# Small inputs packed into two transfers, quantiser loads held until the w_up sums are done, and 64 partial sums added ahead of the last pieces' landing, in an eight-core transformer layer

## The chip, the cores and the metric

The kernel runs on the 8 cores of one Trainium2 chip. Each core takes 1024 of the 8192 rows of the activations and a full copy of the weights, with no exchange between cores. The metric is the device time of the slowest core in microseconds (us). All loads and stores of a core run on its 16 DMA engines.

## The reference, cut to what matters

```python
def ternary_quant(w):
    scale = jnp.mean(jnp.abs(w)) + 1e-8
    q = jnp.clip(jnp.round(w / scale), -1.0, 1.0) * scale
    return w + jax.lax.stop_gradient(q - w)

# x: (2, 4096, 2048)
state = butterfly(x @ W_b_rank @ W_b_state)            # folded into small matrices
x = layernorm(x + state @ W_c_rank @ W_c_model + D_vec * x)
up   = x @ ternary_quant(W_up).T                       # W_up, W_gate: (8192, 2048)
gate = x @ ternary_quant(W_gate).T
x = layernorm(x + (silu(up) * gate) @ ternary_quant(W_down).T)   # W_down: (2048, 8192)
```

The scale of a weight is the mean of its absolute values over all 16.8 million elements. So no element of `W_up` can be quantised before all of `W_up` (64 MB in float32) has been read once and summed, and since it does not fit on the chip, nearly all of it is read again to be quantised.

## The kernel before, in words

Each weight is cut into 64 chunks of 128 x 2048 float32 (1 MB). The work has four stages.

**Stage 1, sums of w_up and the attention part.** SyncE (SP) issues one load after another on its queue: 63 whole chunks of w_up into eight buffers `slot[0..7]` (L204), the eight tiles of `u` among them (L194), then the last chunk in four pieces of 128 x 512 (L206), each with a semaphore `d_l[q]` of its own. ScalarE (ACT) and VectorE (DVE) share the sums of absolute values (L446, L584), one column of `acc_u` (128 x 68) each; the half chunks are L480 and L624, the pieces 0 and 2 are ACT's (L484), 1 and 3 DVE's (L628). Between these sums the eight tiles of `u` go through transposes (L335), the folded low-rank matmuls (L346, L359), the layer norm and the transposes back (L320). Six small inputs are loaded on ACT's queue (L433 to L438): selection matrices, `wcb`, `d_vec`, the identity, `wcm` and `wbf`. The fold (L293 to L308) needs `wcb` and `wcm`; the first transposes need the identity and follow the fold on TensorE (PE).

**Threshold.** When `v_st` and `a_wst` say that all sums are there, PE multiplies `acc_u[:, 0:68]` by ones (L371), which gives the column totals on every partition; DVE adds the 68 columns (L642) and makes three scaled thresholds of the total (L633 to L637). Then DVE quantises the first chunk in four parts (L649, L652) and PE starts on it (L395).

**Stage 2, up, n = 0 to 63.** The order is fixed in the program of each engine. The last eight chunks of the sums are still in `slot[0..7]` and are quantised from there. Chunk n >= 8 is loaded once more by SP into `stq[n % 3]` (L219), quantised by DVE, and used by PE in 32 matmuls of 128 x 512 into `ps[n % 4]`. ACT evicts each with silu (L514). PE may write `ps[n % 4]` only when silu n - 4 has freed it (L385). SP may load chunk n only when chunk n - 3 has been quantised; the first three (n = 8, 9, 10) wait only for the end of the attention part (L214 to L216). Meanwhile ACT reads w_gate and w_down a first time for their sums: `load_sum` (L488) on its own queue into two buffers `sts`, `chunk_sum` (L493), two loads in flight; the next load is issued by ACT itself after each sum. ACT's program has the order written out: two sums, silu 0, two sums, silu 1, and so on up to silu 6; then one sum after each silu (none after 16, 28, 40 and 52). Silu 7 thus stands behind 16 sums.

**Stage 3, gate, n = 64 to 127** is like stage 2 with thresholds from L366; **stage 4, down, n = 128 to 191** accumulates in four blocks (L404), with the second layer norm at the end.

Of the kernel before, what the change touches and what calls it, by code (L numbers as in the profile page):

```python
# [9 lines left out]
AXX = mybir.AxisListType.X  # L10
# [4 lines left out]
D = 2048  # L15
# [8 lines left out]
def build_core():  # L24
    nc = bass.Bass("TRN2", target_bir_lowering=False, dynamic_dma_scratch_size=8192)

    u_in = nc.dram_tensor("u", [T, D], F32, kind="ExternalInput").ap()
    wb_in = nc.dram_tensor("w_b_rank", [128, DC * 64], F32, kind="ExternalInput").ap()
    ax_in = nc.dram_tensor("a_x_sel", [16, 512], F32, kind="ExternalInput").ap()
    wcb_in = nc.dram_tensor("w_c_rank_b_state", [128, 256], F32, kind="ExternalInput").ap()  # L30
    wcm_in = nc.dram_tensor("w_c_model", [128, D // 2], F32, kind="ExternalInput").ap()
    dvec_in = nc.dram_tensor("d_vec", [1, D], F32, kind="ExternalInput").ap()
    wu_in = nc.dram_tensor("w_up", [EC, 128, CH], F32, kind="ExternalInput").ap()
    wg_in = nc.dram_tensor("w_gate", [EC, 128, CH], F32, kind="ExternalInput").ap()
    wd_in = nc.dram_tensor("w_down", [EC, 128, CH], F32, kind="ExternalInput").ap()
    ident_in = nc.dram_tensor("ident", [128, 128], F32, kind="ExternalInput").ap()
    out = nc.dram_tensor("out", [T, D], F32, kind="ExternalOutput").ap()
# [8 lines left out]

    d_ident, d_wb, d_dv = sem("d_ident"), sem("d_wb"), sem("d_dv")
    d_ax, d_wcb, d_wcm = sem("d_ax"), sem("d_wcb"), sem("d_wcm")
    d_u = [sem(f"d_u{t}") for t in range(TT)]
# [21 lines left out]

    ident = EN(nc.sbuf_tensor("ident_s", [128, 128], F32))
    identb = EN(nc.sbuf_tensor("identb", [128, 128], BF16))
# [23 lines left out]
    with ExitStack() as s:  # L97
        dvb = s.enter_context(nc.sbuf_tensor("dvb", [128, D], F32))
        ufm = [s.enter_context(nc.sbuf_tensor(f"ufm{i}", [128, D], BF16)) for i in range(2)]
        sb = [s.enter_context(nc.sbuf_tensor(f"sb{i}", [128, D], BF16)) for i in range(2)]  # L100
        gf = s.enter_context(nc.sbuf_tensor("gf", [64, D], BF16))
        wbq = s.enter_context(nc.sbuf_tensor("wbq", [128, DC * 64], BF16))
        rb = [s.enter_context(nc.sbuf_tensor(f"rb{i}", [64, 128], BF16)) for i in range(2)]
        wbf = s.enter_context(nc.sbuf_tensor("wbf", [128, DC * 64], F32))
        s.enter_context(nc.sbuf_tensor("pad", [128, 2432 + CH - DC * 64], F32))
        junk = s.enter_context(nc.sbuf_tensor("junk", [128, CH], BF16))
# [7 lines left out]
    with ExitStack() as s:  # L114
        axsel_s = s.enter_context(nc.sbuf_tensor("axsel_s", [16, 512], F32))
        dv_s = s.enter_context(nc.sbuf_tensor("dv_s", [1, D], F32))
        a01_s = s.enter_context(nc.sbuf_tensor("a01_s", [16, 32], F32))
        a23_s = s.enter_context(nc.sbuf_tensor("a23_s", [16, 32], F32))
        hi_s = s.enter_context(nc.sbuf_tensor("hi_s", [16, 256], F32))
        lo_s = s.enter_context(nc.sbuf_tensor("lo_s", [16, 256], F32))  # L120
        lox_s = s.enter_context(nc.sbuf_tensor("lox_s", [128, 256], F32))
        m_s = s.enter_context(nc.sbuf_tensor("m_s", [128, 512], F32))
        wcb_s = s.enter_context(nc.sbuf_tensor("wcb_s", [128, 256], F32))
        wcm_s = s.enter_context(nc.sbuf_tensor("wcm_s", [128, D // 2], F32))
        h_s = s.enter_context(nc.sbuf_tensor("h_s", [128, 256], F32))
        g2t_s = s.enter_context(nc.sbuf_tensor("g2t_s", [128, 64], F32))
# [5 lines left out]
    ax_s, sel_s = axsel_s[:, 0:128], axsel_s[:, 128:512]  # L132
    wcr_s, wbsT_s = wcb_s[:, 0:128], wcb_s[:, 128:256]

# [54 lines left out]
    with nc.Block() as block:  # L189

        @block.sync
        def _(e):
# [54 lines left out]
        def _(e):  # L247
            e.memset(ones[:], 1.0).then_inc(p_ones, 1)
            e.wait_ge(d_ident, 16)
            e.tensor_copy(out=identb[:], in_=ident[:]).then_inc(p_idb, 1)  # L250
            e.wait_ge(d_wb, 16)
            e.tensor_copy(out=wbq[:], in_=wbf[:]).then_inc(p_wbq, 1)
            for t in range(TT):
# [16 lines left out]
        def _(e):  # L270
# [20 lines left out]
            for half in range(2):  # L291
                for ch in range(2):
# [9 lines left out]
                     start=False, stop=True).then_inc(t_fold, 1)  # L302
            e.wait_ge(d_wcm, 16)
            for k in range(4):
# [3 lines left out]
                         start=True, stop=True).then_inc(t_fold, 1)  # L308
            e.wait_ge(d_ident, 16)

# [14 lines left out]
            for t in range(TT):  # L325
# [3 lines left out]
                for q in range(4):  # L329
# [3 lines left out]
                    for j in range(4):  # L333
                        c = 4 * q + j
                        tp = e.transpose(ps_u[k % 2][:, 128 * j:128 * (j + 1)],  # L335
                                         slot[8 + t][:, 128 * c:128 * (c + 1)], ident[:])
                        if j == 3:
                            tp.then_inc(t_ut, 1)
# [29 lines left out]

            e.wait_ge(v_st, len(vec) + 3)
            e.wait_ge(a_wst, len(sca) + 3)  # L370
            e.matmul(ps_r[:, 0:68], ones[:], acc_u[:, 0:68], start=True, stop=True).then_inc(t_h, 1)  # L371
            e.wait_ge(a_sT, 2 * TT)
# [59 lines left out]
        def _(e):  # L432
            e.dma_start(out=axsel_s[:], in_=ax_in).then_inc(d_ax, 16)  # L433
            e.dma_start(out=wcb_s[:], in_=wcb_in).then_inc(d_wcb, 16)
            e.dma_start(out=dv_s[:], in_=dvec_in).then_inc(d_dv, 16)
            e.dma_start(out=ident[:], in_=ident_in).then_inc(d_ident, 16)
            e.dma_start(out=wcm_s[:], in_=wcm_in).then_inc(d_wcm, 16)
            e.dma_start(out=wbf[:], in_=wb_in).then_inc(d_wb, 16)  # L438

# [97 lines left out]
        def _(e):  # L537
# [82 lines left out]
            for i in range(6 * TT, EC - 2, 2):  # L620
# [163 lines left out]
```

## Time and profile before

| what | us |
|---|---|
| median of 3 runs (1593.15 to 1594.95) | 1593.63 |
| the profiled execution, device time | 1593.74 |
| its span on the slowest core (core 7) | 1592.2 |
| spans of the 8 cores | 1581.3 to 1592.2 |
| PE busy | 1415.8 (89%) |
| DVE busy | 947.1 (59%) |
| ACT busy | 484.4 (30%) |
| DMA, mean over the span | 270 GB/s |

All rows are of core 7 unless they name another, and all times in them are counted from the start of its span. The page of the profile gives busy times and, in its section 4, the chain of work that ended last, followed back from the last instruction.

### The profile page before, as it was taken

To read this page: it belongs to the slowest core of one execution; us is meant where nothing else is said; L and a number is where in the kernel's file an instruction comes from. 1 tells how busy PE (TensorE), PEld (TensorE's weight loads), DVE (VectorE), ACT (ScalarE), POOL (GpSimd) and SP (SyncE) were. 2 spreads that over 40 slices of the span, in tenths; PEclk is the share of its full clock that TensorE was granted. 3 is DMA by queue.
4 is the path that set the end of the run, shared out by engine and by line. 5 is a ranking of instruction groups with operands and counts; after the bars stand their busy time and mean duration, and the time that the engine had idled before them with its cause. 6 is when DMAs were issued, how large, how long until landed. Compare 5 with 4: busy or idle time off the path is not lost.

```text
span 1592.2 us, 17194 instructions; the slowest of 8 cores (1581.3 to 1592.2 us)
## 1 busy us (share of the span) xinstructions
PE 1415.8 (89%) x6600; PEld 658.0 (41%) x6600; DVE 947.1 (59%) x725; ACT 484.4 (30%) x527; POOL 50.0 (3%) x47
## 2 busy tenths in 40 slices
PE   6433209979999999999999999999999999999997
PEld 3322104434444444444444444444444444444443
DVE  2754536535555555556677667766655655755675
ACT  2655434444444443443333333300011010000104
POOL 1222100000000000000000000000000000000000
PEclk9566559989999999999999999999999999999999
DMA  9999996999999999899999999944545544444545
GB/s 299 342 337 340 339 331 234 292 312 328 330 333 318 320 317 314 306 311 339 335 335 336 339 338 335 340 159 154 175 173 212 192 157 153 159 158 148 197 158 212
DMA packets 63026, 430.22 MB, mean 270 GB/s; under 512 B 6609, under 2 KB 6865, under 8 KB 12001
## 3 DMA queue, kind: packets, MB, share of 16 engines
q1 hardware_dynamic: 42752, 285.23, 51.7%
q10 hardware_dynamic: 19042, 135.51, 25.7%
q0 software_dynamic: 1152, 8.39, 1.2%
q8 instruction: 53, 0.87, 0.2%
q14 instruction: 27, 0.22, 0.1%
HBM read 412.33 MB, written 16.78 MB: 270 GB/s over the span
## 4 chain that ended last, share of the span: by engine, by line
PE 80%; DMA 16%; ACT 2%; DVE 1%; issue 1%; SPq 0%; ACTq 0%; DVEq 0%
PE ps L395 51%; PE ps L404 28%; DMA slot<-w_up 6%; DMA slot<-u 5%; DMA sts<-w_gate 5%; ACT sts L493 1%; PE ps_u L335 1%; DVE acc_u L584 0%; ACT slot L446 0%; DVE bnst L601 0%; PE ps_r L346 0%; SPq L204 0%; DVE slot L597 0%; PE ps_s L320 0%; DVE z L658 0%
## 5 line engine op out<-in xcount | busy, mean ns | idle before, releaser
L395 PE MATMUL ps<-s_fm,tern 128*128 128x512 bf16 x4096 | 889.2, 380 | 11.5 <-ACT hid L514 9.5
L395 PEld LDWEIGHTS ps<-s_fm,tern 128*128 128x128 bf16 x4096 | 401.6, 98 | 498.1 <-issue 18.5
L649 DVE TENSOR_SCALAR tern<-stq,hc 128x2048 bf16<-128x2048 f32 x180 | 231.6, 1287 | 468.9 <-PE ps L395 319.4
L652 DVE SCALAR_TENSOR_TENSOR tern<-stq,hc,tern 128x2048 bf16<-128x2048 f32 x180 | 423.2, 2351 | 19.5 <-DVE tern L649 0.9
L404 PE MATMUL ps<-tern,hid 128*128 128x512 bf16 x1920 | 414.7, 379 | 0.0
L493 ACT ACTIVATE sts<-sts 128x2048 f32<-128x2048 f32 x128 | 244.4, 1910 | 324.3 <-DMA sts<-w_down 215.9
L404 PEld LDWEIGHTS ps<-tern,hid 128*128 128x128 bf16 x1920 | 187.8, 98 | 226.8 <-issue 0.5
L523 ACT ACTIVATE z<-z,nmr,rstd 128x512 f32<-128x512 f32 x32 | 23.0, 800 | 442.4 <-DMA z<-z_scr 442.4
L514 ACT ACTIVATE hid<-ps,hc 128x1024 bf16<-128x1024 f32 x64 | 71.2, 1114 | 148.0 <-PE ps L395 134.9
L335 PE MATMUL ps_u<-ident_s,slot 128*128 128x128 f32 x128 | 30.7, 421 | 74.7 <-DMA slot<-u 69.0
L446 ACT ACTIVATE slot<-slot 128x2048 f32<-128x2048 f32 x37 | 70.6, 1912 | 53.0 <-DMA slot<-w_up 52.9
L690 DVE SCALAR_TENSOR_TENSOR hid<-ps,hc,hid 128x1024 bf16<-128x1024 f32 x64 | 81.8, 1277 | 0.0
L584 DVE TENSOR_REDUCE acc_u<-slot 128x1 f32<-128x2048 f32 x22 | 50.2, 2281 | 27.4 <-DMA slot<-w_up 27.4
L335 PEld LDWEIGHTS ps_u<-ident_s,slot 128*128 128x128 f32 x128 | 24.5, 221 | 81.9 <-issue 81.4
L371 PE MATMUL ps_r<-acc_u,ones 128*128 128x68 f32 x2 | 0.7, 437 | 53.3 <-DVE acc_u L628 53.3
L258 POOL TENSOR_TENSOR slot<-slot,dvb 128x512 f32<-128x512 f32 x32 | 40.5, 1296 | 105.1 <-PE ps_u L335 105.1
L592 DVE CAST rb<-ps_r 64x128 bf16<-64x128 f32 x8 | 2.3, 283 | 48.9 <-PE ps_r L346 48.9
L404 PE MATMUL ps<-ternx,hid 128*128 128x512 bf16 x128 | 27.8, 379 | 0.0
L597 DVE TENSOR_TENSOR slot<-slot,ps_y 128x512 f32<-128x512 f32 x32 | 20.6, 683 | 9.6 <-PE ps_y L359 8.5
L658 DVE SCALAR_TENSOR_TENSOR z<-ps,hc,z 128x512 f32<-128x512 f32 x32 | 22.1, 744 | 6.8 <-PE ps L404 6.8
L464 ACT CAST ufm<-ps_u 128x512 bf16<-128x512 f32 x32 | 18.5, 586 | 24.6 <-PE ps_u L335 24.5
L493 ACT ACTIVATION_READ_ACCUMULATOR sts<-sts 128x1 f32 x128 | 24.0, 187 | 0.0
(82 smaller groups left out, 293.6 us busy)
## 6 DMA issues: line engine op xcount, KB each, us to landing
sts<-w_gate ACTq DMA_DIRECT2D x64, 1024.0 KB, 10.6
sts<-w_down ACTq DMA_DIRECT2D x64, 1024.0 KB, 9.2
stq<-w_gate SPq DMA_DIRECT2D x64, 1024.0 KB, 9.4
stq<-w_down SPq DMA_DIRECT2D x64, 1024.0 KB, 5.5
slot<-w_up SPq DMA_DIRECT2D x63, 1024.0 KB, 22.7
stq<-w_up SPq DMA_DIRECT2D x56, 1024.0 KB, 11.4
slot<-u SPq DMA_DIRECT2D x8, 1024.0 KB, 27.5
z_scr<-slot POOLq DMA_DIRECT2D x8, 1024.0 KB, 14.1
```

The costliest lines, as they stand in the source:

```text
L258: e.tensor_tensor(out=slot[8 + t][:, 512 * q:512 * (q + 1)], in0=slot[8 + t][:, 512 * q:512 * (q + 1)], in1=dvb[:, 512 * q:512 * (q + 1)], ...
L335: tp = e.transpose(ps_u[k % 2][:, 128 * j:128 * (j + 1)], slot[8 + t][:, 128 * c:128 * (c + 1)], ident[:])
L395: mm = e.matmul(pp[:, 512 * h:512 * (h + 1)], tern[n % 3][:, 128 * c:128 * (c + 1)], s_fm[:, T * c + 512 * h:T * c + 512 * (h + 1)], start ...
L404: mm = e.matmul(ps[t // 2][:, 512 * (t % 2):512 * (t % 2 + 1)], hid[:, T * (4 * g + k) + 128 * t:T * (4 * g + k) + 128 * (t + 1)], tern_of ...
L446: e.activation(out=(w if i < EC - RES else junk)[:], in_=w[:], func=AF.Abs, accum_out=acc_u[:, i:i + 1]).then_inc(a_wst, 1)
L493: e.activation(out=sts[j % 2][:], in_=sts[j % 2][:], func=AF.Abs, accum_out=acc_s[:, j:j + 1]).then_inc(a_st, 1)
L514: e.activation(out=hid[:, T * n:T * (n + 1)], in_=ps[n % 4][:], func=AF.Silu, scale=col(0, 2)).then_inc(a_silu, 1)
L523: e.activation(out=zb[b][:, 512 * t:512 * (t + 1)], in_=zb[b][:, 512 * t:512 * (t + 1)], func=AF.Identity, scale=rstd1[:, t:t + 1], bias=n ...
L584: e.tensor_reduce(out=acc_u[:, i:i + 1], in_=slot[i % 8][:], axis=AXX, op=ALU.add, apply_absolute_value=True).then_inc(v_st, 1)
L649: e.tensor_scalar(out=dst[:, lo:hi], in0=src[:, lo:hi], scalar1=col(m, 1), scalar2=None, op0=ALU.is_lt).then_inc(v_qa, 1)
L652: e.scalar_tensor_tensor(out=dst[:, lo:hi], in0=src[:, lo:hi], scalar=col(m, 0), in1=dst[:, lo:hi], op0=ALU.is_gt, op1=ALU.subtract).then_ ...
L690: e.scalar_tensor_tensor(out=hid[:, T * i:T * (i + 1)], in0=ps[i % 4][:], scalar=col(1, 2), in1=hid[:, T * i:T * (i + 1)], op0=ALU.mult, o ...
```

## The change

1. `ident`, `wcr` and `wbs_t` become one input of 128 x 384 (`wcbi_s`), and `w_c_model` and `w_b_rank` another of 128 x 2048 (`wmb_s`). The loads on ACT's queue go from six to four. The fold on PE and the cast of `wbf` on GpSimd (POOL) both wait for the larger one.
2. SP waits for all sums of w_up before it issues the first load to be quantised (n = 8).
3. DVE adds the 64 columns that don't belong to the last four pieces into `accr[:, 0:1]` right behind the half chunk. PE multiplies that column and the four columns of the pieces by ones and accumulates all five in one PSUM column; DVE takes the thresholds from there, with no sum over 68 columns.

```diff
             for n in range(RES, 3 * EC):
                 if n == RES:
+                    e.wait_ge(v_st, len(vec) + 3)
+                    e.wait_ge(a_wst, len(sca) + 3)
                     e.wait_ge(t_y, 4 * TT)
...
-            e.wait_ge(d_ident, 16)
-            e.tensor_copy(out=identb[:], in_=ident[:]).then_inc(p_idb, 1)
-            e.wait_ge(d_wb, 16)
-            e.tensor_copy(out=wbq[:], in_=wbf[:]).then_inc(p_wbq, 1)
+            e.wait_ge(d_wcb, 16)
+            e.tensor_copy(out=identb[:], in_=ident).then_inc(p_idb, 1)
+            e.wait_ge(d_wmb, 16)
+            e.tensor_copy(out=wbq[:], in_=wbf).then_inc(p_wbq, 1)
...
-            e.wait_ge(d_wcm, 16)
+            e.wait_ge(d_wmb, 16)
...
-            e.wait_ge(v_st, len(vec) + 3)
-            e.wait_ge(a_wst, len(sca) + 3)
-            e.matmul(ps_r[:, 0:68], ones[:], acc_u[:, 0:68], start=True, stop=True).then_inc(t_h, 1)
+            e.wait_ge(v_red, 1)
+            e.matmul(ps_r[:, 0:1], ones[:], accr[:, 0:1], start=True, stop=False)
+            for q in range(4):
+                if q % 2:
+                    e.wait_ge(v_st, len(vec) + 2 + q // 2)
+                else:
+                    e.wait_ge(a_wst, len(sca) + 2 + q // 2)
+                mm = e.matmul(ps_r[:, 0:1], ones[:], acc_u[:, 64 + q:65 + q], start=False, stop=(q == 3))
+            mm.then_inc(t_h, 1)
...
             e.dma_start(out=axsel_s[:], in_=ax_in).then_inc(d_ax, 16)
-            e.dma_start(out=wcb_s[:], in_=wcb_in).then_inc(d_wcb, 16)
+            e.dma_start(out=wcbi_s[:], in_=wcb_in).then_inc(d_wcb, 16)
             e.dma_start(out=dv_s[:], in_=dvec_in).then_inc(d_dv, 16)
-            e.dma_start(out=ident[:], in_=ident_in).then_inc(d_ident, 16)
-            e.dma_start(out=wcm_s[:], in_=wcm_in).then_inc(d_wcm, 16)
-            e.dma_start(out=wbf[:], in_=wb_in).then_inc(d_wb, 16)
+            e.dma_start(out=wmb_s[:], in_=wmb_in).then_inc(d_wmb, 16)
...
+            e.wait_ge(v_st, len(vec) + 1)
+            e.wait_ge(a_wst, len(sca) + 1)
+            e.tensor_reduce(out=accr[:, 0:1], in_=acc_u[:, 0:64], axis=AXX, op=ALU.add).then_inc(v_red, 1)
             for q in (1, 3):
                 e.wait_ge(d_l[q], 16)
...
             e.wait_ge(t_h, 1)
-            e.tensor_reduce(out=accr[:, 0:1], in_=ps_r[:, 0:68], axis=AXX, op=ALU.add).then_inc(v_red, 1)
-            e.wait_ge(v_red, 1)
-            threshold(0, accr)
+            threshold(0, ps_r)
```

## Rows read from the trace of the kernel before

**Rows 1.** The cores: span and mean granted TensorE clock.
```profile
core 4: 1581.3 us, clock 0.946
...
core 7: 1592.2 us, clock 0.942
```

**Rows 2.** The chain that ended last, in order of time: start us, us, what.
```profile
28.44 29.30 DMA slot<-u
...
237.03 16.39 DMA sts<-w_gate
...
330.14 354.84 PE ps L395 x1632
```

**Rows 3.** DMA from 0 to 234.4 us, then to 238.83 us with SP's queue.
```profile
DMA packets 11509, 77.75 MB, mean 332 GB/s; under 512 B 1283, under 2 KB 1539, under 8 KB 2301
...
DMA packets 11716, 79.13 MB, mean 331 GB/s; under 512 B 1305, under 2 KB 1561, under 8 KB 2345
...
q1 hardware_dynamic: 11095, 77.72, 96.5%
```

**Rows 4.** DMA, 230 to 290 us in 40 slices; then ACT's sum loads, median to landing.
```profile
GB/s 340 388 382 332 288 309 333 311 306 333 339 213 87 33 98 426 208 71 279 339 22 44 289 421 421 224 0 131 322 426 431 87 22 273 399 300 360 60 82 339
...
sts<-w_gate ACTq DMA_DIRECT2D x12, 1024.0 KB, 6.6
```

**Rows 5.** Timeline, 235 to 241 us: start, us, engine, line, operation [idle before, releaser].
```profile
235.65 0.69 DVE L628 TENSOR_REDUCE acc_u<-slot 128x1 f32<-128x512 f32 x1 [1.50 <-DMA slot<-w_up]
...
236.66 1.01 ACTq L488 DMA_DIRECT2D sts<-w_gate  x2
...
238.83 0.69 DVE L628 TENSOR_REDUCE acc_u<-slot 128x1 f32<-128x512 f32 x1 [2.49 <-DMA slot<-w_up]
239.73 0.50 PEld L371 LDWEIGHTS ps_r<-acc_u,ones 128*128 128x128 f32 x2 [53.56 <-issue]
...
240.54 0.23 DVE L642 TENSOR_REDUCE accr<-ps_r 128x1 f32<-128x68 f32 x1 [1.03 <-PE ps_r L371]
240.88 0.15 DVE L633 TENSOR_SCALAR hc<-accr 128x1 f32<-128x1 f32 x1
```

**Rows 6.** Timeline of core 6, the same two piece sums of DVE.
```profile
232.72 0.69 DVE L628 TENSOR_REDUCE acc_u<-slot 128x1 f32<-128x512 f32 x1 [1.26 <-DMA slot<-w_up]
...
234.05 0.69 DVE L628 TENSOR_REDUCE acc_u<-slot 128x1 f32<-128x512 f32 x1 [0.64 <-DMA slot<-w_up]
```

**Rows 7.** Timeline, the one-column total of w_gate and its threshold.
```profile
684.60 0.41 PEld L366 LDWEIGHTS ps<-accr,ones 128*128 128x128 f32 x2
...
685.20 0.16 DVE L633 TENSOR_SCALAR hc<-ps 128x1 f32<-128x1 f32 x1 [3.28 <-PE ps L366]
```

**Rows 8.** Timeline, SP's loads to be quantised, and DVE behind the eleventh chunk's matmuls.
```profile
216.60 8.12 SPq L219 DMA_DIRECT2D stq<-w_up  x3
...
289.84 54.06 SPq L219 DMA_DIRECT2D stq<-w_up  x7
...
339.75 1.28 DVE L649 TENSOR_SCALAR tern<-stq,hc 128x2048 bf16<-128x2048 f32 x1 [14.33 <-PE ps L395]
```

**Rows 9.** Waits, 195 to 420 us (total us, times, longest): core 7, then core 4.
```profile
PE ps L395 <- ACT hid L514: 9.5, 2, 8.6
...
PE ps L395 <- ACT hid L514: 0.5, 2, 0.2
```

**Rows 10.** ACT's queue q10 (packets, MB, share), from 0 to 290, then to 328.5 us.
```profile
q10 hardware_dynamic: 2127, 12.40, 12.5%
...
q10 hardware_dynamic: 2992, 18.70, 17.0%
```

**Rows 11.** Busy us by engine, 260 to 270 us; last three: PE clock, DMA share, GB/s.
```profile
260.00:270.00 10.00, 10.00 (x49) 4.47 (x46) 5.78 (x3) 6.22 (x8) 0.00 (x0) 1.00 0.56 213
```

**Rows 12.** Timeline, the last step of the fold and the cast of wbf.
```profile
24.55 6.51 PE L306 MATMUL ps_f<-wcm_s,g2t_s 64*64 64x512 f32 x8 [0.47 <-DVE g2t_s L576]
...
27.41 1.04 POOL L252 CAST wbq<-wbf 128x1024 bf16<-128x1024 f32 x1 [9.57 <-DMA wbf<-w_b_rank]
```

More of the change, by code:

```diff
@@ L27, in build_core @@
     u_in = nc.dram_tensor("u", [T, D], F32, kind="ExternalInput").ap()
-    wb_in = nc.dram_tensor("w_b_rank", [128, DC * 64], F32, kind="ExternalInput").ap()
+    wmb_in = nc.dram_tensor("w_c_model_b_rank", [128, 2048], F32, kind="ExternalInput").ap()
     ax_in = nc.dram_tensor("a_x_sel", [16, 512], F32, kind="ExternalInput").ap()
-    wcb_in = nc.dram_tensor("w_c_rank_b_state", [128, 256], F32, kind="ExternalInput").ap()
-    wcm_in = nc.dram_tensor("w_c_model", [128, D // 2], F32, kind="ExternalInput").ap()
+    wcb_in = nc.dram_tensor("w_c_rank_b_state_ident", [128, 384], F32, kind="ExternalInput").ap()
     dvec_in = nc.dram_tensor("d_vec", [1, D], F32, kind="ExternalInput").ap()
@@ L35, in build_core @@
     wd_in = nc.dram_tensor("w_down", [EC, 128, CH], F32, kind="ExternalInput").ap()
-    ident_in = nc.dram_tensor("ident", [128, 128], F32, kind="ExternalInput").ap()
     out = nc.dram_tensor("out", [T, D], F32, kind="ExternalOutput").ap()
@@ L44, in sem @@
         return EN(nc.semaphore(name))
-    d_ident, d_wb, d_dv = sem("d_ident"), sem("d_wb"), sem("d_dv")
-    d_ax, d_wcb, d_wcm = sem("d_ax"), sem("d_wcb"), sem("d_wcm")
+    d_dv, d_ax, d_wcb, d_wmb = sem("d_dv"), sem("d_ax"), sem("d_wcb"), sem("d_wmb")
     d_u = [sem(f"d_u{t}") for t in range(TT)]
@@ L69, in build_core @@
     p_ones, p_idb, p_wbq, p_z = sem("p_ones"), sem("p_idb"), sem("p_wbq"), sem("p_z")
-    ident = EN(nc.sbuf_tensor("ident_s", [128, 128], F32))
     identb = EN(nc.sbuf_tensor("identb", [128, 128], BF16))
@@ L103, in build_core @@
         rb = [s.enter_context(nc.sbuf_tensor(f"rb{i}", [64, 128], BF16)) for i in range(2)]
-        wbf = s.enter_context(nc.sbuf_tensor("wbf", [128, DC * 64], F32))
-        s.enter_context(nc.sbuf_tensor("pad", [128, 2432 + CH - DC * 64], F32))
+        wcbi_s = s.enter_context(nc.sbuf_tensor("wcbi_s", [128, 384], F32))
+        s.enter_context(nc.sbuf_tensor("pad", [128, 2432 + CH - 384], F32))
         junk = s.enter_context(nc.sbuf_tensor("junk", [128, CH], BF16))
@@ L122, in build_core @@
         m_s = s.enter_context(nc.sbuf_tensor("m_s", [128, 512], F32))
-        wcb_s = s.enter_context(nc.sbuf_tensor("wcb_s", [128, 256], F32))
-        wcm_s = s.enter_context(nc.sbuf_tensor("wcm_s", [128, D // 2], F32))
+        wmb_s = s.enter_context(nc.sbuf_tensor("wmb_s", [128, 2048], F32))
         h_s = s.enter_context(nc.sbuf_tensor("h_s", [128, 256], F32))
@@ L132, in build_core @@
     ax_s, sel_s = axsel_s[:, 0:128], axsel_s[:, 128:512]
-    wcr_s, wbsT_s = wcb_s[:, 0:128], wcb_s[:, 128:256]
+    wcr_s, wbsT_s = wcbi_s[:, 0:128], wcbi_s[:, 128:256]
+    ident = wcbi_s[:, 256:384]
+    wcm_s, wbf = wmb_s[:, 0:1024], wmb_s[:, 1024:2048]
     with ExitStack() as s:
@@ L308, in _ @@
                          start=True, stop=True).then_inc(t_fold, 1)
-            e.wait_ge(d_ident, 16)
             def s_transposes(t):
@@ L335, in _ @@
                         tp = e.transpose(ps_u[k % 2][:, 128 * j:128 * (j + 1)],
-                                         slot[8 + t][:, 128 * c:128 * (c + 1)], ident[:])
+                                         slot[8 + t][:, 128 * c:128 * (c + 1)], ident)
                         if j == 3:
@@ L767 @@
     common = {
-        "w_b_rank": np.ascontiguousarray(by_partition(np.asarray(L0_attn_W_b_rank, np.float32))),
         "a_x_sel": np.ascontiguousarray(np.concatenate([ax.reshape(16, 128), _SEL], 1)),
-        "w_c_rank_b_state": np.ascontiguousarray(np.concatenate([wcr, by_partition(wbs_t)], 1)),
-        "w_c_model": np.ascontiguousarray(np.asarray(L0_attn_W_c_model, np.float32).reshape(64, 2, D // 2)
-                                          .transpose(1, 0, 2).reshape(128, D // 2)),
+        "w_c_rank_b_state_ident": np.ascontiguousarray(
+            np.concatenate([wcr, by_partition(wbs_t), np.eye(128, dtype=np.float32)], 1)),
+        "w_c_model_b_rank": np.ascontiguousarray(np.concatenate([
+            np.asarray(L0_attn_W_c_model, np.float32).reshape(64, 2, D // 2).transpose(1, 0, 2).reshape(128, D // 2),
+            by_partition(np.asarray(L0_attn_W_b_rank, np.float32))], 1)),
         "d_vec": np.ascontiguousarray(np.asarray(L0_attn_D_vec, np.float32).reshape(1, D)),
@@ L776 @@
         "w_down": wd,
-        "ident": np.eye(128, dtype=np.float32),
     }
```

## The prediction

> **What bounds the kernel now.** I read the cores first. Core 7 has the longest span, 1592.2 us, and core 4 the shortest, 1581.3 [rows 1]; the program is the same on both, so some 11 us lie in waits that differ between them. Then the chain that ended last. It has three parts. Up to about 240 us it runs over loads of w_up and u; from 237.03 over ACT's loads of w_gate for its sums; from 330.14 to the end over matmuls without a gap [rows 2]. So two stretches can be shortened: the time until all of w_up has landed and is summed, and the stretch from there to 330.14, in which the chain isn't PE's but that of ACT's sum loads. The waits say why: PE waited 9.5 us on core 7 for ACT's silu, 8.6 of it at once, and 0.5 us on core 4 [rows 9]. ACT's order is fixed, and silu 7 stands behind 16 sums, each behind its load.
>
> PE's second wait ends at 330.14. The chunk after it takes until 339.75, when DVE's wait for it ends [rows 8], 9.6 us; the other 50 chunks' worth of the 1632 matmuls take (354.84 - 9.6) / 50 = 6.90 us each [rows 2]. So the wait also costs 2.7 us of slower matmuls behind it. 9.5 and 2.7 less PE's 0.5 on core 4 make 11.7, about the whole difference of the two spans.
>
> **Part 1, the loads held back: which transfers they stand before.** SP issues the loads of chunks 8, 9 and 10 at 216.60, right behind the pieces [rows 8]. The needed data (64 chunks and 8 tiles of u, 72 x 1.0486) are 75.50 MB, but SP's queue has moved 77.72 MB by 238.83, when the last piece is at hand [rows 3]. So 2.22 MB of the held loads went before it. The packets of 2 KB are the pieces': the difference of "under 8 KB" and "under 2 KB" is 762 at 234.4 and 784 at 238.83, so 22 of their 512 packets were left at 234.4, 0.05 MB, and they took 4.4 us while 1.38 - 0.05 = 1.33 MB of other data went by. The pieces' end is a straggling tail on few of the 16 DMA engines, while the others already work on the held loads.
>
> *Landing of the last piece.* With the others idle, the tail can be shorter. Lower bound: nothing, if the stragglers are slow by themselves. Upper bound: the queue's best slice is 431 GB/s [rows 4], 27 GB/s for one engine, so that 22 packets on one engine take 1.7 us and not 4.4, a gain of 2.7; and if the 0.89 MB (2.22 - 1.33) of held loads that were through at 234.4 had also taken bandwidth from the pieces, at 332 GB/s 2.7 more, 5.4 in all. I take 1.8: between DVE's two pieces lie 3.18 us on core 7 [rows 5], but 1.33 on core 6 [rows 6], whose tail was short.
>
> The Trainium skill, DMA: Bandwidth & Descriptors, section Queues, rings and completion order, says that each DMA engine takes a queue's descriptors in the order of its ring. By that rule a held load never stood before a piece on the same engine, only beside it in the memory system. Rows 3 can't decide it, as they don't tell engines apart. The landing term would be near zero by it, and the sum below 1.8 more.
>
> *ACT's sum loads.* ACT issues the first two at 236.66 [rows 5]; the second lands 16.4 us later [rows 2], where the median of such a load in this stretch is 6.6 [rows 4]. In front of them are the tail and the held loads. With these held until about 238, the pair has the engines nearly to itself. Alone it would be 9.8 us ahead, but the three held loads (3.15 MB, 9.5 us at 332 GB/s) then fall beside the next sum loads. There is room: the slices after 246.5 us go down to 33 and 0 GB/s [rows 4], and from 260 to 270 the DMA share is 0.56 [rows 11]. I take a lead of 6 us for ACT's chain; bounds are 0 (all idle room lost again) and 9.8.
>
> From the issue of chunk 11 at 289.84 [rows 8] the DMA engines serve both streams. That issue hangs on PE's pace and comes 2.3 us earlier (below), at 287.5. By the lead, ACT's queue is then where it was at 293.5: 12.40 MB at 290 [rows 10] and 3.5 us more at the 213 GB/s of the stretch [rows 11], 13.15 MB. For silu 7 it needs what it had at 328.5, 18.70 MB. The remaining 5.55 MB at the pace of before, (18.70 - 12.40) / 38.5 = 0.164 MB per us, take 33.8 us, to 321.3; the same 1.6 us as before from 328.5 to 330.14 make 323. So PE resumes at 323 and not at 330.14: 7.1 us. Its own work would let it start at 330.14 - 9.5 - 2.3 = 318.3, so a wait of 4.7 us stays. Of the 2.7 us of slow matmuls behind it I take back 1 (0 to 2.7, the wait is shorter but does not go).
>
> *What the wait of SP holds back.* Behind it on SP's queue stand only the loads of chunks 8 and later. They are first read when chunk 8 is quantised, shortly before 289.84, since SP's issue at that time waits for just that. Issued at about 238, they have 45 us: nothing.
>
> **Part 2, the threshold.** Before: DVE's last sum ends at 238.83 + 0.69 = 239.52, the first threshold starts at 240.88 [rows 5], 1.36 us. After: PE's weight load starts 0.21 behind the sum as before (239.73), and from the weight load of a one-column total to its threshold lie 685.20 - 684.60 = 0.60 us [rows 7], with PE's slower clock here some 0.1 more, 0.9 in all. Gain 0.5 (0.3 to 0.7). The new sum over 64 columns takes about the 0.23 of the one over 68 (L642) [rows 5] and lies in DVE's wait of 1.50 us ahead of its first piece; without this cover it would cost 0.23. The first four one-column matmuls run while PE has nothing to do.
>
> PE's start on chunk 0 so comes 1.8 + 0.5 = 2.3 us earlier. This alone gives nothing at the end on core 7, as long as silu 7 sets the resumption; it is inside the 7.1 us.
>
> **Part 3, the small inputs.** Same bytes, two issues fewer on ACT's queue, and DMA is saturated either way, so no gain (0 to 0.3 us). A cost: the last step of the fold starts at 24.55 on `wcm`, but the larger transfer is complete only when `wbf` is, at 27.41 [rows 12]. The fold and the first transposes come 2.9 us later. The tiles of u behind it are late by no more than that, while the load of u issued at 28.44 lands 29.3 us later [rows 2]: that much is queued before it, so the DMA engines don't run dry. Cost nothing; if the cover were gone, 2.9.
>
> **The sum**, against the profiled execution: 1593.74 - 7.1 (PE resumes earlier) - 1.0 (slow matmuls) = 1585.6. The other cores have shorter waits and would stay below core 7. That execution is 0.1 above the median of the runs, so I give **1585.5 us**.
>
> **The rivals.**
> *The wait of PE goes altogether.* If the lead is 9 us or more, or the landing gains 4, PE loses neither the 9.5 nor the 2.7, and starts 2.3 earlier: 1593.74 - 14.5 = 1579.2. For it: core 4 has almost no such wait. Against: both streams are on saturated engines from 290 us. Chance 0.14.
>
> *The tail is the straggling engines' own.* If the engines with the 22 packets were already at their own limit, nothing lands earlier, the sum loads are issued 1.8 later than I forecast, and all behind them: 1585.5 + 1.8 = 1587.3. For it: 44 KB in 4.4 us can be the pace of one slow engine. Against: core 6's short tail [rows 6]. Chance 0.18. The ring order of the Trainium skill's page stands behind this case.
>
> *The wait moves to a later silu*, as the three loads are paid back between 300 and 400 us, where little is idle: half of the gain, 1589.5. Chance 0.07.
>
> *The held loads only change places.* The lead is used up in 240 to 255 us, when three held and two sum loads go at once, and silu 7 comes only by the earlier issue of the sum loads (1.8) ahead, or not at all: 1591.9 to 1593.7. The point is whether the idle slices behind 246.5 us can be filled. Chance 0.17. That the change doesn't do what it says belongs here: if no engine idles or gives way, it is 1593.2.
>
> *Slower.* The 2.22 MB that went before 238.83 now go in the stretch in which ACT's chain ends last. If they push the sum loads back one for one, 2.22 MB at 332 GB/s are 6.7 us, silu 7 comes so much later, and the time is 1600.4; with half of it, 1597. It decides from where the DMA share between 245 and 290 us is full. Against: 0.56 of before. Chance 0.06.
>
> **How the numbers follow.** My forecast has 0.38 (its own range, from the bounds of lead and landing, 1581 to 1589.5). A measurement here can tell about 0.2%, 3.2 us, from no change. Faster by more: 0.38 + 0.18 + 0.14 + 0.07 = 0.77. Within: 0.17. Slower: 0.06. The range takes in the first rival's lower end and most of the third: 1579 to 1592.5, which leaves out some 0.15.
>
> **What would show it.** SP's queue at the end of the last piece has moved 75.5 MB; DVE's last piece sum starts near 237 on core 7; the first two sum loads land within 8 us; weight load to threshold is 0.7; silu 7 starts near 321.5 and PE's waits on silu total under 5 us on every core; the DMA share of 250 to 270 us rises. I am wrong if the first sum loads still take 12 us or more, if PE's wait stays at 9 us, or if another core becomes the longest by a wait of its own.

## The result and the profile after

| | before | after |
|---|---|---|
| median of nine runs each on the same chip | 1594.95 us | 1599.08 us |
| after / before, 95% interval | | 1.0022 [1.0013, 1.0032] |
| profiled execution, device time | 1593.74 us | 1600.54 us |
| its span on the slowest core | 1592.2 (core 7) | 1599.0 (cores 2 and 3) |
| PE's waits on core 7, 195 to 420 us | 9.5 us | 13.2 us |

The ratio and its interval leave out executions in which the cores of one die, or of both, ran at a lower granted clock (two of the nine of before, at 1760 and 1765 us); the medians of the table are of all. The change makes the kernel slower by 0.22%. I had forecast 1585.5 us with a range up to 1592.5; 1599.08 is far outside, and it is the case with the least chance, "Slower" (1597 to 1600.4).

The page of after, its first line, the shares of the chain by engine, and the group of PE's matmuls with what it waited for:

```profile
span 1599.0 us, 17213 instructions; the slowest of 8 cores (1590.4 to 1599.0 us)
...
PE 80%; DMA 16%; ACT 2%; issue 1%; DVE 1%; ACTq 0%; SPq 0%; DVEq 0%
...
L399 PE MATMUL ps<-s_fm,tern 128*128 128x512 bf16 x4096 | 891.6, 381 | 14.6 <-ACT hid L516 13.0
```

The waits of PE for ACT, 13.0 us of 14.6 on the slowest core, have the place of those in [rows 9]. The cores (compare [rows 1]):

```profile
core 2: 1599.0 us, clock 0.942
...
core 4: 1590.7 us, clock 0.945
...
core 7: 1595.0 us, clock 0.941
```

Core 4 had 0.5 us of waits on silu in [rows 9] and is 9.4 us longer now; its waits (total, times, longest) from 195 to 420 us, and then those of core 7:

```profile
PE ps L399 <- ACT hid L516: 8.6, 1, 8.6
PE ps L399 <- DVE tern L655: 1.6, 1, 1.6
```

```profile
PE ps L399 <- ACT hid L516: 7.7, 1, 7.7
PE ps L399 <- DVE tern L655: 5.5, 2, 3.9
```

The long waits now lie on core 4 too: PE's waits are 10.8 us in the mean of the 8 cores, against 5.2 before. The chain of after on core 7 (start, us, what), beside [rows 2]:

```profile
238.31 13.12 DMA sts<-w_gate
...
253.59 11.00 DMA sts<-w_gate
...
314.78 14.29 DMA sts<-w_gate
329.15 2.01 ACT sts L495 x2
```

The second sum load lands after 13.12 us, where it was 16.39, but the next in the chain takes another 11.00. The end of the w_up sums and ACT's first sums in the timeline of core 7:

```profile
237.18 0.22 DVE L630 TENSOR_REDUCE accr<-acc_u 128x1 f32<-128x64 f32 x1 [0.18 <-DVE acc_u L626]
...
238.47 0.69 DVE L633 TENSOR_REDUCE acc_u<-slot 128x1 f32<-128x512 f32 x1 [0.48 <-DMA slot<-w_up]
...
239.46 2.32 SPq L218 DMA_DIRECT2D stq<-w_up  x3
...
239.97 0.16 DVE L638 TENSOR_SCALAR hc<-ps_r 128x1 f32<-128x1 f32 x1 [0.81 <-PE ps_r L374]
...
245.03 1.91 ACT L495 ACTIVATE sts<-sts 128x2048 f32<-128x2048 f32 x1 [6.52 <-DMA sts<-w_gate]
...
264.67 1.91 ACT L495 ACTIVATE sts<-sts 128x2048 f32<-128x2048 f32 x1 [3.03 <-DMA sts<-w_gate]
```

The held loads are issued at 239.46, 0.30 us behind the last sum (238.47 + 0.69 = 239.16). Up to there DMA has done this on core 7:

```profile
DMA packets 11133, 76.91 MB, mean 322 GB/s; under 512 B 1249, under 2 KB 1377, under 8 KB 1905
...
q1 hardware_dynamic: 10800, 75.50, 94.6%
```

SP's queue has moved the 75.50 MB of needed data and nothing more; in [rows 3] it was 77.72. All queues together are at 76.91 MB, against 79.13 at 238.83 before: 2.2 MB have not been moved. The windows show where (us, busy us of PE, PE's weight loads, DVE, ACT and POOL; last PE's granted clock, DMA share, GB/s):

```profile
236.00:240.00 4.00, 2.31 (x10) 2.26 (x10) 2.53 (x5) 2.31 (x6) 0.00 (x0) 0.50 0.03 12
240.00:250.00 10.00, 8.54 (x31) 3.47 (x32) 9.36 (x14) 2.00 (x2) 0.00 (x0) 0.72 0.97 282
250.00:260.00 10.00, 10.00 (x48) 4.55 (x47) 8.56 (x6) 4.76 (x5) 0.00 (x0) 1.00 0.99 323
260.00:270.00 10.00, 10.00 (x48) 4.51 (x46) 4.94 (x3) 5.54 (x6) 0.00 (x0) 1.00 0.87 302
```

From 236 to 240 us the engines stand nearly still (12 GB/s), and from 240 to 260 they are full, where [rows 11] and the slices of [rows 4] had room.

### The profile page after: what moved, and what is told of

It reads as the page before. It is cut to its first block, busy times and chain, and to the rows that moved or that the text cites. A ratio compares the mean times of both kernels' runs of the same rounds, so it can differ in the third digit from the quotient of the medians.

```text
span 1599.0 us, 17213 instructions; the slowest of 8 cores (1590.4 to 1599.0 us)
## 1 busy us (share of the span) xinstructions
PE 1416.9 (89%) x6608; PEld 658.1 (41%) x6608; DVE 946.8 (59%) x725; ACT 486.9 (30%) x527; POOL 49.5 (3%) x47
## 4 chain that ended last, share of the span: by engine, by line
PE 80%; DMA 16%; ACT 2%; issue 1%; DVE 1%; ACTq 0%; SPq 0%; DVEq 0%
PE ps L399 51%; PE ps L408 27%; DMA slot<-w_up 10%; DMA sts<-w_gate 5%; ACT sts L495 1%; ACT slot L448 1%; DMA dv_s<-d_vec 1%; PE ps_u L275 0%; PE ps_f L305 0%; PE ps_u L333 0%; PE ps_r L344 0%; ACT s_fm L454 0%; DVE bnst L603 0%; PE ps_r L292 0%; DVE z L661 0%
## 5 line engine op out<-in xcount | busy, mean ns | idle before, releaser
L399 PE MATMUL ps<-s_fm,tern 128*128 128x512 bf16 x4096 | 891.6, 381 | 14.6 <-ACT hid L516 13.0
L333 PE MATMUL ps_u<-wcbi_s,slot 128*128 128x128 f32 x128 | 30.4, 417 | 78.9 <-DMA slot<-u 74.0
L333 PEld LDWEIGHTS ps_u<-wcbi_s,slot 128*128 128x128 f32 x128 | 24.1, 218 | 86.0 <-issue 85.3
```

The source lines that it names most:

```text
L333: tp = e.transpose(ps_u[k % 2][:, 128 * j:128 * (j + 1)], slot[8 + t][:, 128 * c:128 * (c + 1)], ident)
L399: mm = e.matmul(pp[:, 512 * h:512 * (h + 1)], tern[n % 3][:, 128 * c:128 * (c + 1)], s_fm[:, T * c + 512 * h:T * c + 512 * (h + 1)], start ...
```

## The experiments

From the profiled execution of each kernel I read the same events on all 8 cores in the timelines; the table has their means (starts in us, except the end of the last w_up sum). "Waits" is what PE waits for silu and quantised chunks between 260 and 700 us. The last column is not from the profiled execution alone: it is the mean span of the 8 cores over all executions that the ratio uses (83 for before, 5 to 11 for the others).

| kernel | after / before | last w_up sum | PE, chunk 0 | 1st, 2nd, 4th sum | silu 7 | waits | mean span | of all |
|---|---|---|---|---|---|---|---|---|
| before | 1 | 237.8 | 240.8 | 247.4, 251.7, 259.8 | 320.6 | 5.2 | 1585.3 | 1590.7 |
| the change | 1.0022 [1.0013, 1.0032] | 238.6 | 241.0 | 243.5, 249.5, 263.7 | 330.0 | 10.8 | 1594.4 | 1594.0 |
| hold only | 1.0019 [1.0010, 1.0028] | 238.3 | 241.2 | 243.3, 249.8, 263.6 | 330.1 | 10.7 | 1594.2 | 1593.1 |
| threshold only | 1.0019 [0.9999, 1.0039] | 240.9 | 243.3 | 250.3, 254.6, 262.2 | 325.5 | 6.2 | 1590.4 | 1591.6 |
| small inputs only | 0.9996 [0.9985, 1.0007] | 240.2 | 243.1 | 249.9, 253.8, 262.3 | 325.0 | 6.4 | 1589.4 | 1589.8 |
| change, no hold | 1.0007 [0.9996, 1.0017] | 240.5 | 242.9 | 250.2, 253.8, 262.1 | 326.8 | 7.5 | 1591.6 | 1591.5 |
| later hold | 1.0021 [1.0010, 1.0032] | 238.3 | 241.3 | 243.4, 246.6, 255.5 | 330.3 | 11.2 | 1593.8 | 1595.0 |
| sums behind pieces | 0.9970 [0.9958, 0.9982] | 241.0 | 244.0 | 243.7, 247.0, 260.7 | 321.0 | 3.1 | 1586.5 | 1586.7 |
| the same and hold | 0.9983 [0.9973, 0.9993] | 239.9 | 242.8 | 242.0, 244.5, 261.0 | 322.2 | 4.9 | 1588.0 | 1588.1 |
| fewer early sums | 0.9957 [0.9941, 0.9973] | 240.4 | 243.3 | 250.0, 254.1, 262.4 | 311.3 | 1.6 | 1584.2 | 1584.6 |
| change, fewer sums | 0.9980 [0.9953, 1.0006] | 238.3 | 240.7 | 243.1, 249.2, 263.2 | 314.5 | 3.5 | 1584.9 | 1586.7 |
| no hold, fewer sums | 0.9972 [0.9947, 0.9996] | 240.9 | 243.3 | 250.2, 254.1, 262.1 | 312.5 | 2.0 | 1585.0 | 1586.1 |
| hold, slower SP | 0.9995 [0.9965, 1.0024] | 238.6 | 241.5 | 243.7, 250.3, 264.4 | 327.5 | 8.2 | 1591.4 | 1591.3 |
| no hold, fewer, behind | 0.9941 [0.9915, 0.9968] | 240.1 | 242.5 | 241.9, 245.2, 260.2 | 308.4 | 2.3 | 1585.0 | 1583.4 |

One thing has to be seen first: the trace that my prediction rests on is not typical of its kernel. Its last w_up sum ends at 237.8, while the three kernels without the hold have 240.2 to 240.9. SP's queue from 0 to 200 us on core 7 in before, after and small inputs only:

```profile
q1 hardware_dynamic: 8900, 64.85, 96.0%
```

```profile
q1 hardware_dynamic: 8764, 63.88, 96.0%
```

```profile
q1 hardware_dynamic: 8831, 64.37, 96.5%
```

In the mean of the cores it is 64.84 MB in that execution and 64.00 to 64.21 in the thirteen others, whatever their change, in a stretch that no change touches but the small inputs. 0.8 MB at 332 GB/s are 2.4 us. The last column says the same: the 83 executions of before have mean spans of 1588.1 to 1597.1 us, 1590.7 in the mean, and the profiled one, with 1585.3, lies below every one of them. What made it faster stays open. So the hold is judged below against the three kernels without it ("unheld": threshold only, small inputs only, change without hold), not against the trace of before.

**Each part alone.** The hold is two lines:

```diff
                 if n == RES:
+                    e.wait_ge(v_st, len(vec) + 3)
+                    e.wait_ge(a_wst, len(sca) + 3)
```

> Before with SP's hold alone. Idle-engine theory (the engines that finish their share of w_up early have nothing to do until the slowest has finished; the 2.2 MB that they moved in this time before now stand in the stretch in which ACT's sum loads end last): the whole loss of the change is here, 4 to 6 us slower than before, silu 7 some 7 us later on the middle core, DMA share of 230 to 240 us under 0.7. Small-inputs theory (in the changed kernel SP's queue is 1 MB behind at 200 us already, which the packed inputs cause): only half, 1.5 to 2.5 us slower.

> Before with the new threshold alone. Both theories: last sum to first threshold 0.81 us instead of 1.36, PE starts 0.55 earlier, and the time moves by 0 to -0.5 us, as silu 7 and not PE's start sets the end on the slowest core.

> Before with the two packed inputs alone. Idle-engine theory: within 0.5 us of before, SP's queue at 200 us at 64.7 MB on core 7 as before. Small-inputs theory: 2 to 3 us slower, with SP's queue near 63.7 MB at 200 us.

> The changed kernel without the hold. Idle-engine theory: 0 to 1 us faster than before, so 4 to 6 us faster than the changed kernel. Small-inputs theory: 2 us slower than before.

Hold only repeats the change in every column of the table and in the ratio (1.0019 against 1.0022); the change without it is not to be told from before. The hold is the cause. Threshold only has an interval from no change to 0.4%, which says little by itself; the change without hold contains the same threshold and its interval ends at 1.0017. The small inputs do nothing that these runs can tell (0.9985 to 1.0007).

The hold makes PE start 2 us earlier (241.0 to 241.3 against 242.9 to 243.3), brings the first sum 6.6 us forward (243.5 against 250.1) and the second 4.3. But the fourth is 1.5 us late (263.7 against 262.2), and silu 7 4.2 us (330.0 against 325.8). The gain is lost between the second and the fourth sum, and more is lost behind it.

**Where is it lost?** Two theories. In one, the three held loads collide with ACT's loads 2 to 4 in the 20 us behind the pieces, so that a place farther back would be harmless. In the other, it is a debt: bytes not moved while the engines idled must be moved before silu 7 wherever the loads are put. The next kernel moves the held loads behind ACT's early sums:

```diff
                 if n == RES:
+                    e.wait_ge(a_st, 6)
```

> Before, with chunks 8 to 10 held until six of ACT's sums of w_gate are done (about 268 us), so that they don't stand beside ACT's second to fourth sum load. Theory A (idle engines, a byte budget): the engines idle at 230 to 240 us all the same and the bytes come still later, silu 7 no earlier than with the plain hold (330 us on the mean core), time 1599 to 1602. Theory B (only the order counts: the held loads push ACT's loads 2 to 4 back at 240 to 260 us): the fourth sum starts near 255 and not 263.6, silu 7 comes near 320, PE's wait shrinks to 3 to 5 us and the time is 3 to 5 us below before.

Core 7, timeline: the fourth sum, SP's issue, a later sum, silu 7, and PE behind it.

```profile
254.49 1.91 ACT L494 ACTIVATE sts<-sts 128x2048 f32<-128x2048 f32 x1 [0.51 <-ACT sts L494]
...
265.28 1.27 SPq L220 DMA_DIRECT2D stq<-w_up  x3
...
280.68 1.91 ACT L494 ACTIVATE sts<-sts 128x2048 f32<-128x2048 f32 x1 [4.58 <-DMA sts<-w_gate]
...
325.09 1.11 ACT L515 ACTIVATE hid<-ps,hc 128x1024 bf16<-128x1024 f32 x1 [0.51 <-ACT sts L494]
326.46 9.87 PE L396 MATMUL ps<-s_fm,tern 128*128 128x512 bf16 x38 [7.22 <-ACT hid L515]
```

The collision is gone: the fourth sum is at 255.5 in the mean, 8 us earlier than with the hold. Nothing of it is left at silu 7, 330.3 in the mean, and the kernel is as slow as the change. The collision theory falls. DMA from 270 to 290 us is now full (share 0.99 and 0.97 in the two halves, in the mean of the cores, where small inputs only has 0.76 and 0.83): the debt is paid there instead.

**ACT's loads ahead of the held ones.** Instead of holding SP's loads, put ACT's first two before them on the same queue:

```diff
+            e.wait_ge(p_z, 4 * TT)
+            e.wait_ge(t_r, TT)
+            for j in range(2):
+                e.dma_start(out=sts[j][:], in_=chunk_src(EC + j)).then_inc(d_s[j], 16)
...
-            load_sum(0)
-            load_sum(1)
```

> Before, with ACT's first two sum loads issued by SP right behind the pieces and ahead of chunks 8 to 10, with no hold: the order of the hold without its idle time. Theory A: engines that finish their share early go on with the sum loads, SP's queue loses nothing, first sum near 244 and fourth near 257, silu 7 at 318 to 320 instead of 325, PE's wait down by 5 us, time 3 to 6 us below before. Theory B: the same sign, the same size as e5.

> The same, and chunks 8 to 10 held until the sums of w_up are done as in the change. The sum loads now fill the engines during the pieces' tail (2.1 MB for the 1.9 MB that the hold left idle). Theory A: nearly nothing is idle, so the loss of the hold is gone, within 1 us of e6. Theory B: the held loads still stand beside loads 2 to 4, so 4 us above e5.

Without hold the first sum comes as early as with it (243.7), no engine idles (share 0.98 from 230 to 240 us in the mean; 0.52 in the change), and silu 7 is 4.8 us earlier than unheld, although PE starts latest of all, at 244.0. The ratio is 0.9970, a real gain. With the hold on top PE starts 1.2 us earlier, silu 7 is 1.2 us later, and the ratio 0.9983; these two intervals overlap, so a further cost of the hold is not shown here, but no gain is either; I had expected the two within 1 us of each other, and their mean spans over all executions are 1588.1 and 1586.7.

**The silu that stands behind the sums.** If silu 7 is what costs, fewer sums ahead of it must help more than anything at the pieces:

```diff
-            twice, none = range(7), (16, 28, 40, 52)
+            twice, none = range(5), (28, 52)
```

> Before, with 14 and not 16 sums ahead of silu 7 (two sums behind silu 0 to 4 only, and none behind 28 and 52 only; the sum of w_gate is still complete in time). If PE's wait comes from ACT's order of work, 2.1 MB less ahead of silu 7 at the 0.16 MB per us of ACT's queue there are up to 13 us: the wait of 6 us is gone on most cores, 1 us stays at a later silu, time 5 to 7 us below before. If the wait were DMA's total, it would only move to silus 12 or 16 and the time would not change.

> The changed kernel with 14 sums ahead of silu 7, as in the run with fewer early sums. Theory: the hold brings the last piece and PE's start 2.1 us and the threshold 0.55 us forward, and this was worth nothing only because ACT's sums set the end. With 2 sums fewer ahead of silu 7 it comes near 316, PE's own work wants it at 318, so PE's wait is under 1 us, and the earlier start counts: 1.5 to 2.5 us below the 0.9957 of the run with fewer sums alone, a ratio near 0.994 to 0.995. Rival (the idle bytes are paid back at a later silu): PE waits 2 to 4 us at silus 11 to 16, ratio near 0.997.

> The same without the hold: ratio 0.995 to 0.996 by the theory (threshold 0.5 us earlier than in the run with fewer sums alone). By the rival it is the faster of the two by 2 us or more.

Silu 7 then stands behind 14 sums and not 16, and starts 14 us earlier (311.3 against 325 to 327): two loads of 1.05 MB at the 0.164 MB per us of my prediction are 12.8. No wait on silu is left before 345 us, and this is 0.43% faster, the largest gain of a single edit. Its size is less sure than its sign: the change without hold and with the same edit, on another chip, is 0.28% below before, with an interval of 0.04 to 0.53%. The hold can now show what its earlier start is worth: PE starts 2.6 us earlier than without it (240.7, 243.3), silu 7 is 2.0 us later and the waits are 1.5 us longer (3.5, 2.0), and the mean spans agree (1584.9, 1585.0). Even with silu 7 out of the way, the earlier start is given back. I had expected 0.994 to 0.995 with the hold and 0.995 to 0.996 without; the ratios are 0.9980 and 0.9972, so both expectations missed, and the one with the hold may be no gain at all (its interval reaches 1.0006). The two intervals overlap, and over all executions the mean spans are 1586.7 and 1586.1: the rival's 2 us between the two are not there either.

**SP's loads pulled forward.** PE's earlier start also lets SP issue the loads from chunk 11 earlier, and these share the engines with ACT's. At 310 us the queues of core 7 have moved, first hold only, then small inputs only (SP's q1, ACT's q10):

```profile
q1 hardware_dynamic: 11602, 81.42, 79.3%
q10 hardware_dynamic: 2583, 15.75, 16.2%
```

```profile
q1 hardware_dynamic: 11544, 80.94, 78.3%
q10 hardware_dynamic: 2453, 16.91, 16.2%
```

In the means of the cores it is 81.43 and 15.87 MB held (the change and hold only), 81.05 and 16.34 unheld. A kernel with the hold in which SP lags by a fixed step in PE's work:

```diff
+                if RES + 3 <= n < RES + 11:
+                    e.wait_ge(*mm_done(n - 5))
```

> The hold alone, and SP's loads of chunks 11 to 18 wait besides for the matmuls of chunk n - 5, 3.2 us later each; they have some 14 us until they are read. It tells apart what the hold costs. If a part is that PE's earlier start pulls SP's loads 2 us forward against ACT's (at 310 us SP's queue is 0.4 MB ahead and ACT's 0.45 MB behind of the kernels without hold), silu 7 comes 2 to 3 us earlier than the 330.1 of the hold alone, PE's wait goes from 10.7 to 8, ratio near 1.000. If all of it is the idle engines, silu 7 stays within 1 us of 330 and the ratio at 1.002.

At 310 us it has, on core 7:

```profile
q1 hardware_dynamic: 11520, 80.77, 78.7%
q10 hardware_dynamic: 2594, 15.82, 16.1%
```

SP's queue is 0.65 MB behind hold only on this core (0.58 in the mean) and ACT's is ahead by 0.29 MB in the mean. Silu 7 is 2.6 us earlier than with the hold alone (327.5, 330.1), and the waits fall from 10.7 to 8.2. So SP's loads take part in silu 7's delay of 4.2 us. But 2.6 us is more than their earlier issue costs: the edit sets SP's queue back by 0.58 MB, to 80.81, where the hold had put it 0.38 forward. In proportion, 0.38 / 0.58 of 2.6, it is some 1.7 us, an estimate. The ratio, 0.9995 [0.9965, 1.0024], is compatible with hold only and with before. Over all executions the mean span is 1591.3 (8 of them, 1590.3 to 1592.0) against 1593.1 for hold only (11, 1591.1 to 1594.6), 1.8 us less, though the two were measured on different chips.

**A version that beats both.** No hold, fewer early sums, ACT's first two loads behind the pieces, the threshold and the inputs as in the change:

> No hold, new threshold, packed inputs, 14 sums ahead of silu 7 and ACT's first two sum loads behind the pieces on SP's queue. PE's wait on silu was 0.4 us with 14 sums alone, so the order of the loads can bring nothing more there; if PE starts as late as 244, as in the run with the order alone, it costs 0.5. Ratio 0.995 to 0.996.

0.9941 [0.9915, 0.9968], 1588.67 us. I had given the order of the loads nothing more beside the fewer sums; but on the same chip the kernel without it (no hold, fewer sums) has 0.9972 and a mean span over all executions of 1586.1, this one 1583.4. The intervals of these two ratios overlap, as do those of this kernel and fewer early sums, so the further gain is likely and not shown. The profiled execution, with 1585.0, is the slowest of its eleven. Core 7's only waits of PE for ACT's silu between 260 and 700 us, all behind 345:

```profile
PE ps L401 <- ACT hid L516: 5.1, 4, 2.4
```

## Why the prediction was wrong, step by step

**The landing of the last piece (1.8 us, bounds 0 to 5.4): right.** The change and hold only end the last sum at 238.6 and 238.3, the unheld kernels at 240.2 to 240.9 (middle 240.5): 2.1 us. The loads issued behind the pieces slowed them. Against the trace that the sum starts from there was no such gain (237.8 there, 238.6 after), as that trace was 2.4 us ahead by itself. The rule that I set beside it, the order of each ring by the Trainium skill, DMA: Bandwidth & Descriptors, section Queues, rings and completion order, is about which descriptor an engine takes first; that the landing would stay where it was is what I made of it, and the measured 2.1 us speak against that reading.

**The threshold (0.5 us): right.** From the end of the last sum to the threshold it is 239.97 - 239.16 = 0.81 us, where it was 1.36: 0.55. The sum over 64 columns takes 0.22 us; DVE still waits 0.48 us for the last piece behind it, which covers it. "This alone gives nothing" was also right: the unheld kernels with the new threshold show no gain.

**The small inputs (nothing): right in the sum, wrong in the detail.** I let the fold wait until 27.41. The cast of the large input starts at 20.59 and the last step of the fold at 24.84, on DVE's operand (compare [rows 12]):

```profile
20.59 1.04 POOL L251 CAST wbq<-wmb_s 128x1024 bf16<-128x1024 f32 x1 [5.96 <-DMA wmb_s<-w_c_model_b_rank]
...
24.84 6.51 PE L305 MATMUL ps_f<-wmb_s,g2t_s 64*64 64x512 f32 x8 [0.48 <-DVE g2t_s L578]
```

**The lead of ACT's chain (6 us, carried to silu 7): this is the step that failed.** The lead was there: the first sum came 6.6 us earlier. It did not last. The step that failed is the one from the idle slices to a lead of 6 us that is still there at silu 7, and so PE's resumption at 323 us. I took ACT's queue to be at 13.15 MB at 287.5 us. It was at the first of these rows; the other two are its state at 290 and 328.5 (compare [rows 10]):

```profile
q10 hardware_dynamic: 1759, 11.77, 12.6%
```

```profile
q10 hardware_dynamic: 1834, 12.36, 13.3%
...
q10 hardware_dynamic: 2663, 18.38, 17.6%
```

At 290 us it is 12.36 MB against 12.40: the lead is zero. From 287.5 on my working held. The queue reaches 18.70 MB near 329.5 (18.68 at 329.4, 18.72 at 329.5), 6.93 MB in 42.0 us, which is 0.165 MB per us, about the pace I used. The 1.38 MB that were missing at the start are 8.4 us at my pace, most of the 10.0 between my resumption at 323 and the measured 333.04; 3.6 us lie between the 18.70 MB and PE's start, where I had the 1.6 of before, and the cause of that stays open.

Why there was no lead left: I argued from the idle slices behind 246.5 us that the three held loads had room. They had. But what made the room was that these loads had been moved before 238.83, in time of the engines that nobody else could use: 22 packets of 2 KB were all that was left of the pieces, and ACT's first loads were not yet issued. With the hold, the slices of 1.5 us from 230 to 290 us on core 7 are these (compare [rows 4]):

```profile
GB/s 268 329 262 76 26 7 22 355 257 268 268 289 306 322 273 360 284 339 361 328 388 393 251 371 147 169 410 142 175 339 311 311 257 93 366 279 213 426 131 306
```

The four slices of 76, 26, 7 and 22 GB/s replace 332, 288, 309 and 333. Holding a load does not make it go away: for 6 us the engines do next to nothing, and instead they are full for the 20 us in which ACT's next loads run. The means of the cores, held (the change and hold only) against unheld, show how far the debt reaches. All queues together are 1.6 MB behind at 250 us, 0.4 at 260, 0.3 at 290 and 0.1 at 310, so most of it is paid by 260. ACT's queue alone is 0.3 MB ahead at 250 us, 0.1 behind at 260, 0.3 behind at 290 and 0.5 behind at 310. The bytes came back early; what ACT's chain of loads lost meanwhile did not. My own rival "Slower" had this mechanism, with the condition that the DMA share from 245 to 290 us be full. I set 0.56 of before against it, and that share was read with the 2.22 MB already gone. The share of after is 0.97 to 0.99 up to 260 us, 0.87 to 270 and 0.80 to 290, so the condition was met for a part of the stretch, and that was enough. To judge this condition, the bytes that the change moves into the stretch had to be added first.

Of the signs that I had named, three came: SP's queue at 75.50 MB, the short threshold, and a higher DMA share from 250 to 270 us, which the case "Slower" wanted as well. The others spoke against me: on core 7 DVE's last piece sum started at 238.47 and not near 237, the second sum load took 13.12 us and not 8, silu 7 started at 331.67 and not near 321.5, the waits were long on core 4 as well, and cores 2 and 3 became the longest, where I had let every core stay below core 7. The rival of straggling engines also falls, as the tail did get shorter, and so does the one in which the wait goes altogether.

**SP's earlier issue.** I had it in the working as a starting point (287.5 and not 289.84) and not as a cost: bytes that SP's queue takes before silu 7 are not ACT's. By the means at 310 us it is 0.38 MB more for SP's and 0.48 MB less for ACT's, and 0.48 / 0.164 is 2.9 us. Not all of this is SP's doing: at 290 us, with SP's queue at 78.65 to 78.69 MB in both, ACT's queue was 0.31 MB behind already (12.45 against 12.76), 1.9 us. So silu 7's delay of 4.2 us is some 1.9 from the debt before 290 us, and in the rest SP's earlier loads have a part of about 1.7 (the estimate from hold with slower SP).

**The slow matmuls behind a wait (1.0 us back): wrong in sign,** as the waits grew. There are now two long waits on core 7, and both are paid (the timeline of DVE, ACT and PE; then the clock in the windows, as above):

```profile
314.20 2.35 DVE L655 SCALAR_TENSOR_TENSOR tern<-stq,hc,tern 128x2048 bf16<-128x2048 f32 x1
...
315.22 1.11 ACT L516 ACTIVATE hid<-ps,hc 128x1024 bf16<-128x1024 f32 x1 [0.51 <-ACT sts L495]
...
316.59 8.75 PE L399 MATMUL ps<-s_fm,tern 128*128 128x512 bf16 x32 [3.89 <-DVE tern L655]
...
331.67 1.11 ACT L516 ACTIVATE hid<-ps,hc 128x1024 bf16<-128x1024 f32 x1 [0.51 <-ACT sts L495]
...
333.04 12.18 PE L399 MATMUL ps<-s_fm,tern 128*128 128x512 bf16 x45 [7.69 <-ACT hid L516]
```

```profile
317.00:319.00 2.00, 2.00 (x7) 0.76 (x6) 0.00 (x0) 0.66 (x1) 0.00 (x0) 0.56 0.94 389
334.00:336.00 2.00, 2.00 (x7) 0.61 (x5) 0.00 (x0) 1.49 (x3) 0.00 (x0) 0.50 1.15 340
```

The granted clock is 0.56 and 0.50 of full, at or near the lower of its two levels (1.2 of 2.4 GHz), and the chunk behind the first wait takes 8.75 us where a chunk has 6.9. PE's first row names DVE's tern, which ended at 316.55. I read it as a wait for silu 6, which ended at 316.33: 0.26 us lie between it and PE's start, as between silu 7 (332.78) and 333.04, and behind the tern it would be 0.04. The two ends happen to lie together.

**The sum of it,** in means of the cores against the unheld kernels (1590.5): PE starts 2.1 us earlier, its waits are 4.1 us longer (10.8 against 6.7), and the span is 3.9 us longer. 3.9 + 2.1 - 4.1 leaves 1.9 us, about what the slower matmuls behind one long wait cost (8.75 - 6.9 = 1.9); that they are the whole of it on every core is not shown. The case of slower time was priced at 6.7 us for silu 7 by moving 2.22 MB one for one; it is 4.2.

**The chances.** The case that came had 0.06, the faster ones 0.77, all built on one trace of before. Its early stage was some 2.4 us faster than that of any other profiled execution, and its waits shorter than those of the unheld kernels (5.2 against 6.7). The rival that the loads "only change places" and the slower one should have shared the weight of the forecast, since what spoke against them was a share read without the moved bytes.

## What to carry to other kernels

A load that is queued early on a full queue uses time of the engines that would be lost in the tail of a critical transfer. Before holding it back, count the bytes that now have to go later, add them to the stretch they go into, and look who reads from there; the room seen in the trace may be the room that these loads made. Where an engine waits for work that another does in a fixed order, take work out from ahead of it (here two sums, 0.43 and 0.28% in two kernels), or bring its own transfers forward (0.30%), rather than hold back a neighbour's; and an engine that starts earlier pulls its other loads forward too. Compare the profiled execution with others of the same stage before its absolute times carry a sum.

## What the runs showed of the hardware

- Three 1 MB loads queued behind four pieces of 256 KB, on the same queue, made the last piece land 2.1 us later, although they were issued behind them.
- The same loads of the first 200 us move 64.84 MB in one execution and 64.00 to 64.21 in the other thirteen (means of 8 cores): some 1.2% of difference in a stage bound by DMA, 2.4 us.
- Short waits cost PE next to nothing beyond themselves here. In small inputs only, core 7 waits for silus three times before 345 us, at most 1.33 us, and the whole chunks behind take 7.07 us, at full granted clock where it was read (a chunk in a stretch without waits has 6.9); the 3.89 us above are followed by 8.75.

```profile
322.68 7.07 PE L391 MATMUL ps<-s_fm,tern 128*128 128x512 bf16 x32 [1.05 <-ACT hid L508]
```

```profile
323.00:325.00 2.00, 2.00 (x11) 0.88 (x9) 1.90 (x2) 0.00 (x0) 0.00 (x0) 1.00 1.10 410
```

- One input of 128 x 2048 in place of two of 128 x 1024 was complete 6.8 us earlier on core 7 (20.59 against 27.41, the cast's start) and 6.3 in the mean of the cores (20.0 against 26.3), in the company of the same w_up loads. It also stood behind one issue fewer on ACT's queue; how much of the gain is from that is not shown.
